# Another order of the calls on all engines of an attention and FFN kernel: weight signs between the exponentials of pairs 3 to 5, and the transposing transfers with them

## The edit

All five engines' lists of calls, and JOBS, are written in another order. Among the moves:

- ScalarE: the signs of the gate and up weights (pieces 0 to 3) go between the exponentials of pairs 3, 4 and 5 instead of after those of pair 4; the piece 4 goes ahead of the Silu calls of tile 1.
- SyncE: the two transposes of these weights follow their signs, with no edit of their place in SyncE's list.
- TensorE: the scores of pair 6 come ahead of the output projection of tile 2; the gate and up matmuls of tile 0's first half come ahead of the products of pairs 6 and 7 with v; the first two k projections come ahead of the first q projection; of the seven warm-up matmuls one goes between two loads' transposes; transposes of gated tiles and down matmuls change places.
- VectorE: second statistics, maxima and scales of tokens come earlier or later among the score work, the rounding of the last half tile comes ahead of a down product.

New branches for tiles in TURNED are never taken, since TURNED is empty; with them comes an SBUF buffer `h_codes` that nothing uses. The number and the shapes of the engines' instructions are the same.

```diff
--- before.py
+++ after.py
@@ -41,18 +41,20 @@
 
 HALVED = [6]
 
-JOBS = [('wkvT', 0), ('ctxT', 0), ('wqT', 0), ('xT', 0), ('ctxT', 1), ('wkvT', 1), ('q', 0, 1),
-    ('k', 0, (0, 1), (0, 1)), ('k', 1, (0, 4), (1,)), ('k', 0, (1, 4), (1,)), ('k', 1, (0, 4), (0,)), ('xT', 1),
-    ('k', 0, (1, 4), (0,)), ('v', 0), ('v', 2), ('q', 1, 2), ('xT', 3), ('xT', 2), ('tr', 0, 0), ('tr', 0, 1),
...
 
         HALF = [(t, c) for t in range(NT) for c in range(NG)]
 
...
 
+        def codes_used(eng, t):
+            if t in TURNED:
+                eng.wait_ge(narrowed[t], 1)
+            else:
+                eng.wait_ge(misc_written, misc_no[ht_halves(t)[-1]] + 1)
+
+        def narrow(eng, copy, t):
+            for c in range(NG):
+                eng.wait_ge(*rounded(t, c))
+            k = TURNED.index(t)
+            if k >= 2:
+                eng.wait_ge(turned_in[TURNED[k - 2]], 16)
+            copy(h_codes[:, k % 2, :].rearrange("p (c i) -> p c i", c=NG), h_int[:, t % 2, :, :].bitcast(F16)[:, :, ::2],
+                 scale=256.0, bias=-1536.0).then_inc(narrowed[t], 1)
+
...
             if ROUNDER[t][c] != engine:
                 return
             eng.wait_ge(r_ready, t + 1)
             if t >= 2:
-                eng.wait_ge(misc_written, misc_no[("ht", t - 2, None)] + 1)
+                codes_used(eng, t - 2)
             ops.tensor_scalar(h_int[:, t % 2, c, :], h_sb[:, t % 3, GC * c:GC * c + GC], r_tok[:, 1, t:t + 1], CODED,
                               ALU.mult, ALU.add).then_inc(hint_ready[engine, c], 1)
 
...
@@ -371,14 +392,32 @@
         def _(sp):
             for name in SYNC_LOADS:
                 load(sp, name)
-            for w in range(3):
+            def turn_weights(w):
                 dst = wT[:, w, :, :, :].rearrange("p a k o -> p (a k) o") if w < 2 else \
                     wdT[:, :, :, :].rearrange("p k c o -> p (k c) o")
                 sp.wait_ge(tern_ready, NPIECE * (w + 1))
                 sp.dma_start_transpose(dst, tern[:, w, :]).then_inc(wt_in[w], 16)
-            for t in range(NT):
+
+            def turn_codes(t):
+                sp.wait_ge(narrowed[t], 1)
+                if t >= 2:
+                    sp.wait_ge(misc_written, misc_no[("dn", t - 2)] + 1)
+                sp.dma_start_transpose(hT[:, t % 2, :, :], h_codes[:, TURNED.index(t) % 2, :]).then_inc(turned_in[t], 16)
+
+            def store(t):
                 sp.wait_ge(*finished(t))
                 sp.dma_start(out_v[:, t, :], o_sb[:, t, :]).then_inc(out_done, 16)
+
+            turn_weights(0)
+            turn_weights(1)
+            turn_weights(2)
+            store(0)
+            store(1)
+            store(2)
+            store(3)
+            store(4)
+            store(5)
+            store(6)
             sp.wait_ge(out_done, 16 * NT)
 
         @block.gpsimd
...
             normalise_first(6)
+            moments_to_factors(7)
+            power(7)
+            normalise_second(0)
             widen_k(1, 0, 1)
             round_weights(1)
-            moments_to_factors(7)
             round_weights(2)
-            power(7)
+            gate_up_scales(0)
+            moments_to_factors(8)
             round_weights(3)
-            normalise_second(0)
-            moments_to_factors(8)
             power(8)
+            normalise_second(1)
+            round_weights(4)
             round_tokens(0)
-            normalise_second(1)
...
             round_gated(3, 0)
             round_gated(3, 1)
             round_gated(4, 0)
             round_gated(4, 1)
-            down_scales(3)
-            down_scales(4)
             add_residual(0)
             round_gated(5, 0)
             round_gated(5, 1)
+            down_scales(3)
+            down_scales(4)
+            down_scales(5)
             add_residual(1)
             add_residual(2)
-            down_scales(5)
             down_scales(6)
             add_residual(5)
...
@@ -668,94 +710,94 @@
                                      scale=s_out[:, 2, t:t + 1]).then_inc(misc_read[n % NB], 1)
 
             read('wkvT', 0)
+            read('wkvT', 1)
             read('ctxT', 0)
             read('wqT', 0)
             read('xT', 0)
-            read('wkvT', 1)
+            read('k', 1, (0, 4), (1,))
             read('q', 0, 1)
-            read('k', 1, (0, 4), (1,))
             read('k', 0, (1, 4), (1,))
             read('k', 1, (0, 4), (0,))
+            read('k', 0, (1, 4), (0,))
             read('xT', 1)
-            read('k', 0, (1, 4), (0,))
             read('v', 0)
             read('q', 1, 2)
+            read('tr', 0, 0)
+            read('tr', 0, 1)
             read('xT', 3)
...
+            read('aT', 1)
             read('xT', 4)
             sum_magnitudes(1)
-            read('aT', 1)
             sum_magnitudes(2)
             read('aT', 2)
             read('tr', 3, 0)
             read('tr', 3, 1)
+            ternary_signs(0)
             read('mean', 1)
+            ternary_signs(1)
             read('tr', 4, 0)
             read('tr', 4, 1)
+            ternary_signs(2)
             read('q', 6, 8)
+            ternary_signs(3)
             read('aT', 3)
-            ternary_signs(0)
-            ternary_signs(1)
-            read('aT', 4)
             read('tr', 5, 0)
             read('tr', 5, 1)
-            ternary_signs(2)
-            ternary_signs(3)
+            read('aT', 4)
+            read('tr', 6, 0)
             read('aT', 5)
-            read('tr', 6, 0)
+            read('tr', 6, 1)
             read('xqT', 0)
-            read('tr', 6, 1)
-            read('xqT', 1)
             read('tr', 7, 0)
             read('tr', 7, 1)
             table(ACT.Silu)
             silu_gate(0, 0)
+            read('xqT', 1)
             silu_gate(0, 1)
+            read('aT', 6)
+            ternary_signs(4)
             read('xqT', 2)
-            read('aT', 6)
             silu_gate(1, 0)
             silu_gate(1, 1)
-            ternary_signs(4)
+            read('aT', 7)
+            read_sum(5)
+            silu_gate(2, 0)
             ternary_signs(5)
-            read('aT', 7)
-            silu_gate(2, 0)
+            read('xqT', 3)
             silu_gate(2, 1)
-            read('xqT', 3)
-            read_sum(5)
-            round_gated(1, 0)
             read('xqT', 4)
             silu_gate(3, 0)
...
@@ -918,112 +963,112 @@
             normalise_first(0)
             read('ctxT', 1)
...
-            add_attention(1)
-            read('xT', 6)
-            second_stats(0)
+            second_stats(1)
+            second_moments(1)
+            score_maxima(5)
             divide_by_sums(3)
-            invert_weight_scale(2)
-            second_moments(0)
-            second_stats(1)
-            score_maxima(5)
-            second_moments(1)
             subtract_maxima(5)
             divide_by_sums(4)
-            token_maxima(0)
-            token_scales(0)
+            score_maxima(6)
+            subtract_maxima(6)
+            token_maxima(1)
             add_attention(2)
+            invert_token_scales(0)
+            invert_weight_scale(2)
             second_stats(2)
-            score_maxima(6)
-            invert_token_scales(0)
+            divide_by_sums(5)
+            score_maxima(7)
+            token_scales(1)
             second_moments(2)
-            subtract_maxima(6)
+            subtract_maxima(7)
+            invert_token_scales(1)
             add_attention(3)
-            token_maxima(1)
             second_stats(3)
-            token_scales(1)
-            divide_by_sums(5)
-            invert_token_scales(1)
-            score_maxima(7)
-            subtract_maxima(7)
             second_moments(3)
             add_attention(4)
+            token_maxima(2)
...
@@ -1034,13 +1079,13 @@
             gated_maxima(5)
             gate_times_up(6, 0)
             gated_scales(5)
+            gate_times_up(6, 1)
             invert_gated_scales(5)
-            gate_times_up(6, 1)
             gated_maxima(6)
             gated_scales(6)
             invert_gated_scales(6)
+            round_gated(6, 1)
             add_down_product(3)
-            round_gated(6, 1)
             add_down_product(4)
             read('ht', 6, 1)
             add_down_product(6)
...
@@ -1257,34 +1302,37 @@
                 if t == 0:
                     pe.wait_ge(wt_in[2], 16)
                 for c in range(NC8):
-                    if c % HC == 0 and c // HC < len(ht_halves(t)):
+                    if t in TURNED:
+                        if c == 0:
+                            pe.wait_ge(turned_in[t], 16)
+                    elif c % HC == 0 and c // HC < len(ht_halves(t)):
                         wait_read(pe, ht_halves(t)[c // HC])
                     last = mm(bank[:, 0:C], hT[:, t % 2, c, :], wdT[:, :, c, :],
                               start=(c == 0), stop=(c == NC8 - 1))
                 last.then_inc(misc_written, 1)
 
             first_warm_up(6)
+            job('wkvT', 0)
```

(196 more changed lines are left out.)

22 lines of the change are left out of this document (10 added, 12 removed), and 20 rows, old and new, of the table JOBS.

## What the kernel has to compute

```python
x = x + xattn(layernorm(x), ctx_512, Wq, Wkv_expand, Wout)     # x: 16 x 56 x 256, ctx: 16 x 1500 x 64
x = x + ffn(layernorm(x), w_gate, w_up, w_down)                # 256 -> 1024 -> 256

def xattn(q, latent_kv, Wq, Wkv_expand, Wout):                 # 16 heads of 16
    k, v = split(latent_kv @ Wkv_expand.T)
    scores = (q @ Wq.T) @ k.T / sqrt(16)                       # per head, causal: only 56 keys count
    return softmax(where(causal, scores, -max)) @ v @ Wout.T

def quant_weight(w): s = mean(abs(w)) + EPS; return clip(round(w / s), -1, 1), s
def quant_act(x):    s = max(abs(x), axis=-1) / 127 + EPS; return clip(round(x / s), -128, 127), s
def qlinear(x, w):   xq @ wq.T * xs * ws
def ffn(x, w_gate, w_up, w_down):
    return qlinear(silu(qlinear(x, w_gate)) * qlinear(x, w_up), w_down)
```

## Baseline

| | before |
|---|---|
| median of 3 runs | 82.53 us (82.23 to 82.57) |
| the profiled execution | 82.23 us, its span 80.5 us |
| TensorE (PE) busy | 75.7 us, 94% of the span |
| VectorE (DVE) busy | 62.5 us, 78% |
| ScalarE (ACT) busy | 57.9 us, 72% |
| GpSimd (POOL) busy | 47.0 us, 58% |
| granted TensorE clock | 0.998 of full speed |

### One profiled run, no edit

The page is one execution under the profiler, slowest core; times in us unless marked ns, Lnnn a source line. Parts: engine busy times, 40 slices in busy tenths (PEclk is TensorE's granted clock), DMA queues, the critical chain, the costliest instruction groups (busy, mean ns, idle before and its releaser), DMA issues.

```text
span 80.5 us, 2742 instructions
## 1 busy us (share of the span) xinstructions
PE 75.7 (94%) x1035; PEld 56.5 (70%) x1035; DVE 62.5 (78%) x157; ACT 57.9 (72%) x104; POOL 47.0 (58%) x117
## 2 busy tenths in 40 slices
PE   4999999999999999999999999999999999999840
PEld 2278758597888897889868789757576367489620
DVE  3452799693857955999299998799999999999520
ACT  0637398992478995504769788799999999999620
POOL 5630589807915970009935967882686915999230
PEclk9999999999999999999999999999999999999999
DMA  0779599993000000000007676000085000001703
GB/s 17 202 220 300 103 358 367 358 403 147 6 0 8 0 4 8 0 0 4 8 0 153 116 142 119 8 0 0 0 155 106 0 0 8 0 0 65 234 31 130
DMA packets 11748, 7.60 MB, mean 94 GB/s; under 512 B 6552, under 2 KB 11480, under 8 KB 11736
## 3 DMA queue, kind: packets, MB, share of 16 engines
q1 hardware_dynamic: 11068, 6.93, 30.6%
q10 hardware_dynamic: 668, 0.51, 2.1%
HBM read 4.95 MB, written 0.92 MB: 73 GB/s over the span
## 4 chain that ended last, share of the span: by engine, by line
PE 56%; DVE 26%; issue 8%; ACT 3%; POOL 2%; POOLq 0%
PE bank L1051 32%; PE sc L1051 13%; DVE h_sb L886 9%; DVE amax L893 8%; PE bank L1175 7%; PE bank L1118 2%; ACT v_wide L611 2%; PE bank L1196 2%; DVE amax L863 1%; DVE mx L817 1%; DVE shifted L824 1%; PE bank L1110 1%; ACT hT L611 1%; POOL y_sb L441 1%; DVE r_tok L903 1%
## 5 line engine op out<-in xcount | busy, mean ns | idle before, releaser
L1051 PE MATMUL sc<-wT,xqT 128*128 128x512 bf16 x56 | 13.3, 379 | 0.0
L428 POOL TENSOR_SCALAR veps<-mv 128x1 f32<-128x1 f32 x13 | 2.5, 190 | 16.5 <-DVE mv L794 8.2
L354 ACT ACTIVATE pT<-bank 128x448 f32<-128x448 f32 x16 | 8.0, 546 | 5.1 <-PE bank L1175 5.0
L886 DVE SCALAR_TENSOR_TENSOR h_sb<-sc,s_out,wf_sb 128x512 f32<-128x512 f32 x14 | 10.2, 740 | 0.0
L642 ACT ACTIVATE wf_sb<-sc,s_out 128x512 f32<-128x512 f32 x14 | 9.4, 689 | 0.9 <-PE sc L1051 0.9
L817 DVE TENSOR_REDUCE mx<-sc 128x16 f32<-128x896 f32 x8 | 8.7, 1088 | 1.7 <-PE sc L1051 1.5
L1051 PEld LDWEIGHTS bank<-v_wide,pT 128*64 128x64 f32 x256 | 8.1, 138 | 1.5 <-issue 1.3
L824 DVE TENSOR_TENSOR shifted<-sc,mx 128x896 f32<-128x896 f32 x8 | 8.7, 1087 | 0.2
L1051 PE MATMUL bank<-v_wide,pT 128*64 128x34 f32 x256 | 8.8, 225 | 0.0
L1051 PEld LDWEIGHTS sc<-wT,xqT 128*128 128x128 bf16 x56 | 5.3, 98 | 5.0 <-DVE h_sb L886 0.5
L1175 PE MATMUL bank<-ident,shifted 128*128 128x128 f32 x64 | 8.6, 277 | 0.0
(11 more groups left out here) (114 smaller groups left out, 160.9 us busy)
## 6 DMA issues: line engine op xcount, KB each, us to landing
wf_sb<-in_L_ffn_w_gate_dram SPq DMA_DIRECT2D x1, 1024.0 KB, 5.5
wf_sb<-in_L_ffn_w_up_dram SPq DMA_DIRECT2D x1, 1024.0 KB, 9.5
wf_sb<-in_L_ffn_w_down_dram SPq DMA_DIRECT2D x1, 1024.0 KB, 11.4
out_dram<-k_wide SPq DMA_DIRECT2D x7, 128.0 KB, 1.8
x_sb<-in_x_dram SPq DMA_DIRECT2D x1, 512.0 KB, 5.0
wq_sb<-in_L_xattn_Wq_dram ACTq DMA_DIRECT2D x1, 256.0 KB, 3.4
x_sb<-in_x_dram SPq DMA_DIRECT2D x1, 256.0 KB, 4.1
wo_sb<-in_L_xattn_Wout_dram SPq DMA_DIRECT2D x1, 256.0 KB, 5.8
```

What stands on the lines that cost most here:

```text
L354: last = nc.scalar.activation(pT[:, i % 2, n0:n0 + 4 * 2 * S].rearrange("p (m b q) -> p m b q", m=4, b=2), bank[:, :].rearrange("p (m b q) ...
L886: nc.vector.scalar_tensor_tensor(h_sb[:, t % 3, cols], SC[:, j % 4, :], s_out[:, 1, t:t + 1], g_sb[:, t % 2, cols], ALU.mult, ALU.mult).th ...
L1051: return nc.tensor.matmul(*a, **k)
```

## Forecast, written ahead of the run

The prediction took TensorE to set the pace, with VectorE busy beside it. 0 to 0.3 us at the end and 0 to 0.3 us from stalls, less about 0.2 us of new ones, made 0.2 us faster: 82.3 us, range 81.4 to 83.1.

## Timing with the edit

Change in run time: -0.63%.

| | before | new order |
|---|---|---|
| median of 20 runs | 82.55 us | 82.06 us |
| range | 82.23 to 83.10 us | 81.72 to 82.65 us |
| the profiled execution | 82.23 us, span 80.5 us | 82.24 us, span 80.5 us |

The new order takes 0.9937 of the time before, 95% interval 0.9917 to 0.9956: 0.5 us faster. Yet the two profiled executions are equally long. The profile of before happens to be the fastest of its 20 runs and that of the new order one of the slower half, so the spans can't be compared; stretches within them can.

What follows compares the result with a forecast made beforehand.

Steps and rivals of the forecast that it cites:

- Another order can only save TensorE's hidden stalls, 0 to 0.3 us: TensorE's list: no matmul added or removed, so reordering saves only short stalls that its busy time hides, 0 to 0.3 us.
- The half tile of gate matmuls that moves ahead only changes places: TensorE, tile 0's first gate matmuls: they swap places with two products with v; tile 6's gate matmuls end as before.
- VectorE's early start: FFN stage: ScalarE and VectorE get the first of the moved half tile earlier, by an estimated 0.5 us.
- Earlier signs and transfers bring nothing by themselves: Gate and up weights: transposes start earlier without gain, as the first gate matmul, at 51.29 us, stands behind other TensorE work.
- 0 to 0.3 us at the end: Kernel's end: a VectorE less behind could start the last product right after the last Silu, for 0.2 to 0.3 us.
- About 0.2 us of new stalls: Loss from new stalls, about 0.2 us, taken off the gains at the end and from stalls.
- The rival: ScalarE's sign pieces delay pair 6's scores or tile 1's Silu; late rounding stalls TensorE: 83.4 us; slower by over 0.5%: 0.24.

## Review

### Why the prediction was right in its range and wrong in its terms

The change reorders three parts: a head (up to the products of pair 1 with v), a middle (the rest of the attention, up to the second half of tile 0's gate and up matmuls, with the signs of the weights in it), and the rest of the FFN stage. The main cause of the 0.5 us: in the middle of the new order TensorE's calls follow each other with cheaper joints. From the scores of pair 2 to the second gate and up matmuls of tile 0 it takes 32.12 instead of 32.56 us, in the new order and just so with the new middle alone. With 0.14 us from the end of the head it comes to these matmuls 0.58 us sooner behind the scores of pair 0, and VectorE's second FFN product, which starts 1.49 us behind them in both orders, with it (42.89 against 43.47 us). From that product to its last output VectorE takes 0.30 us more (24.11 against 23.81 us), and for the first 20 us of this it shows no idle time. What is left, 0.28 us, is the same in three executions with the new order behind the scores of pair 0 (67.00, 67.01 and 67.01 us from there to VectorE's last output, against 67.28 before). The rest of the gain, about 0.2 us, lies in the first 10 us. With the new head and the new middle together and the last stretch as before the kernel took 81.95 us, the whole gain.

- **Direction and size: 0.2 us faster was forecast, 0.5 us measured, 82.06 us against 82.3.** The range, 81.4 to 83.1 us, held it. The middle of the terms, 0 to 0.3 and 0 to 0.3 less 0.2 us, is 0.1 us and not 0.2. That the sum came out on the right side with half of the size is in part luck: one term was too small, one was nothing, and the first stretch had none.
- **"Another order can only save TensorE's hidden stalls, 0 to 0.3 us": right as a mechanism, and the term that was sized wrong.** TensorE's list up to the second gate matmuls became 0.58 us shorter. One example of a joint: the same four matmuls of an output projection take 1.06 us ahead of scores and 0.87 us ahead of a 16-bit transpose. Little of this shows as idle time: TensorE's busy time is 75.7 us before and 75.6 us after, 94% of the span in both. The Trainium skill, "Perfetto Trace Analysis", section "Identifying the Most-Contended Engine", says that matmul busy time is a poor measure of how near TensorE is to its limit. The trace agrees: the stretch shrank by 0.58 us and the share stayed 94%.
- **"The half tile of gate matmuls that moves ahead only changes places": right for TensorE, incomplete for VectorE.** With this one call put back TensorE came from the scores of pair 2 to the second gate matmuls in the same 32.12 us. But VectorE's second product then came 43.43 us behind the scores of pair 0, as late as before, because the first product, for which VectorE had waited 0.79 us, and a division stood in front of it. The prediction gave VectorE's early start, put at 0.5 us, no value; the first product came 1.37 us earlier behind the scores of pair 0 and the first gate matmuls of tile 6 0.27 us earlier, where it had them end as before. In the traces the early call is worth 0.40 us to this list of VectorE (67.40 against 67.00 us). With the division ahead of the first product, as before, it would be worth less, about 0.1 us up to the second product by an estimate from the same rows; that was not run. The times of the two, 0.9985 and 0.9963 of before with overlapping intervals, do not settle it.
- **"Earlier signs and transfers bring nothing by themselves": it holds as far as the traces go, and is beside the point.** In the old order the signs of the gate weights (pieces 0 and 1) stood behind the exponentials of pair 4 and those of the up weights (2 and 3) behind the exponentials of pair 5. There the second transfer landed at about 50.1 us, and the first gate matmul came at 51.29 behind other work; the early signs alone in that order were not run. In the new order they are the condition of the early gate matmuls. With the signs late again and all else new, TensorE stood 0.61 us waiting for the transposed weights and the kernel took 83.05 us, 1.0051 of before (1.0022 to 1.0079).
- **"0 to 0.3 us at the end": nothing.** The prediction read the last product as waiting for the last Silu; in the rows it stands behind VectorE's own list. It started 0.31 us behind the end of that Silu before and 0.39 us in the new order, so VectorE was no less behind. From VectorE's last reciprocal to its last output it is 3.92 us in both.
- **"About 0.2 us of new stalls": about right, 0.30 us, and for two reasons that don't add.** The new order of the last stretch behind the old middle took 82.79 us, 1.0032 of before (1.0013 to 1.0051): VectorE's same calls took 0.30 us longer, and TensorE waited 0.48 us for one of its products. The new middle with the old last stretch lengthened that stretch by 0.25 us by itself, since VectorE had idled 0.44 us more ahead of its second product and had a row maximum of 0.33 us still to do behind it. With both it is 0.30 us; why the two don't add stays open. The kernel with the new head and middle and the old last stretch took 81.95 us, 0.9927 of before (0.9901 to 0.9953), so that the new last stretch has no part in the gain.
- **The first stretch was not in the sum at all.** The gain is 0.5 us and 0.28 us of it lie behind the scores of pair 0, so about 0.2 us lie ahead of them. What the new order does there is to give TensorE both wkv transposes and both ctx transposes before it comes to wq, and the k projections ahead of the first q projection. With the transposes and one warm-up matmul put back the kernel took 82.56 us beside 82.21 us; both needed 67.01 us behind the scores of pair 0, and none of the 12 runs of the first took less than 82.33 us, as 7 of 12 of the second did. But 0.35 us is more than the whole head gains: that mixture, with the k projections right behind the wkv transposes, is slower ahead of the scores of pair 0 than the old head itself, by some 0.3 us. So the order of the transposes matters to the new head; how the 0.2 us are shared between it and the projections, and how they depend on the moment at which TensorE's clock rises, stays open. With the new head alone the gain, 0.9977 (0.9949 to 1.0006), is not clear of noise.
- **The rival, a late rounding ahead of the copy of the last q projection with 83.4 us, did not come.** ScalarE waited 1.46 us for the rounded second piece, but the scores of pair 6 stood behind the products of pair 4 without a wait:

```profile
35.87 1.15 ACT L667 ACTIVATE tern<-wf_sb,minus_magic 128x1024 bf16<-128x1024 f32 x1 [1.46 <-POOL wf_sb L531]
...
38.82 0.54 ACT L650 ACTIVATE qT<-bank 128x448 f32<-128x448 f32 x1
...
39.70 0.36 PE L1096 MATMUL sc<-causal,sel 64*128 64x224 bf16 x4
```

The copy began at 38.82 us and the scores at 39.70. The piece ahead of tile 1's Silu, at 53.54 us, cost TensorE no wait that its rows show.

### What to carry to other kernels

Where one engine looks full and another follows it without a break, ask of a moved call not only when its own engine comes to it, but whose queue it clears: an early half tile was worth nothing to TensorE and something to VectorE, whose list had been ordered for it. A list that looks full by its busy time can still be shortened by putting other kinds of work next to each other. A move that looks worthless can be the condition of another, as the early signs are that of the early matmul, and a move that costs 0.3 us alone can cost nothing behind another one. So cut the lists at points where both orders have done the same calls and time the parts. Where executions begin differently, compare stretches between two named instructions, not spans.

### What the runs showed of the hardware

TensorE's full clock comes at a moment that differs between executions with the same first calls: 32 small transposes took 1.73 us in one and 1.17 us in another, and the scores of pair 0 began anywhere from 9.92 to 11.01 us. The Trainium skill, "TensorE: Matmul & The Clock Gate", section "Part 1: The HAM clock gate", says that the moment of the rise varies between runs; these rows agree. Behind the scores of pair 0 the same list repeats to 0.01 us: 67.00, 67.01 and 67.01 us in three executions, whose times, 82.24, 82.72 and 82.52 us, differ as the starts of these scores do (10.47, 10.94 and 10.76 us). So a large part of the spread of the run times, 81.72 to 82.65 us for the new order, may come from the first stretch.

What a group of matmuls costs depends on the kind that follows it: four output matmuls (128x256, f32) took 1.06 us from start to start ahead of scores, 0.99 us ahead of products with v and 0.87 us ahead of 16-bit transposes, with no idle row. Eight f32 transposes took 1.03 us ahead of products with v and 0.88 us ahead of gate matmuls.
